# DLRM tower: the last hot lot, the Gram products and the loop border of TensorE's order moved

## The edit

The last hot lot is visited ahead of the first side's fifth transposes, and the first side's products then wait for the copy of that fifth group as well. Both halves of these products stand closer together. The second side's fourth and fifth transposes move across the loop's border to the front of the next step, and ScalarE's copies with them. For the last step, layer 1 is split into its dense part and its pairs part, one side's hidden units share the two bankH banks, and parts of it stand around the last transposes and the second side's products.

```diff
-              ("hot", 0, 3), ("cold", 0, 3), ("cold", 0, 4), ("cold", 1, 0), ("hot", 0, 4), ("cold", 1, 1),
+              ("hot", 0, 3), ("cold", 0, 3), ("hot", 0, 4), ("cold", 0, 4), ("cold", 1, 0), ("cold", 1, 1),
...
         def last_hidden1_at(side, m):
-            if side == 0:
-                return bankH[m % 2][:, m // 2 * P:(m // 2 + 1) * P]
-            g = m % 2 * (S // 2) + m // 2 * (P // S)
-            return gram[:, g:g + P // S, :].rearrange("p g j -> p (g j)")
+            return bankH[m % 2][:, side * SB + m // 2 * P:side * SB + (m // 2 + 1) * P]
...
-                    upto = visits(i).index(("hot", 0, NL - 1) if side == 0 else ("cold", 1, NG - 1))
+                    upto = visits(i).index(("cold", side, NG - 1))
...
-            def last_layer1(i, side):
+            def last_layer1_dense(i, side, units):
+                if side == 0 and units[0] == 0:
                     pe.wait_ge(denseT_ready, i + 1)
                     pe.wait_ge(y_ready, i + 1)
+                for m in units:
+                    nc.tensor.matmul(last_hidden1_at(side, m), wd[:, m * P:(m + 1) * P], denseT[:, side * P:(side + 1) * P],
+                                     start=m < 2, stop=False, skip_group_check=True)
+
+            def last_layer1_pairs(i, side, units):
                 pe.wait_ge(pairsT_ready, i * SIDES + (side + 1))
+                for m in units:
                     if m > 1:
                         pe.wait_ge(last_hid1_ready, side * M1 + (m - 1))
                     for c in range(C):
+                        last = nc.tensor.matmul(last_hidden1_at(side, m), wp[:, c, m * P:(m + 1) * P],
+                                                pairsT[:, c, side * P:(side + 1) * P], start=False, stop=c == C - 1,
+                                                skip_group_check=True)
                     last.then_inc(last_hid1_full, 1)
...
                 b = i - 1
+                if not first:
+                    transpose_group(b, 1, 3)
+                    transpose_group(b, 1, 4)
                 hot_piece(i, 0)
...
+                hot_lot(i, 4)
                 transpose_group(i, 0, 4)
-                transpose_group(i, 1, 0)
-                hot_lot(i, 4)
-                transpose_group(i, 1, 1)
                 if not first:
                     layer2(b, 0, range(M1 // 2))
                 products(i, 0, 0)
                 if not first:
                     layer2(b, 0, range(M1 // 2, M1))
+                transpose_group(i, 1, 0)
+                products(i, 0, 1)
+                transpose_group(i, 1, 1)
+                if not first:
+                    layer2(b, 1, range(M1 // 2))
                 transpose_group(i, 1, 2)
                 if not first:
-                    layer2(b, 1, range(M1 // 2))
-                products(i, 0, 1)
-                if not first:
                     layer2(b, 1, range(M1 // 2, M1))
-                transpose_group(i, 1, 3)
-                transpose_group(i, 1, 4)
...
             last = STEPS - 1
+            last_layer1_dense(last, 0, range(M1))
             last_pairs(last, 0)
+            last_layer1_pairs(last, 0, range(2))
+            transpose_group(last, 1, 3)
+            transpose_group(last, 1, 4)
+            last_layer1_pairs(last, 0, range(2, 3))
             products(last, 1, 0)
             products(last, 1, 1)
-            last_layer1(last, 0)
+            last_layer1_pairs(last, 0, range(3, M1))
+            last_layer2(0)
             last_pairs(last, 1)
-            last_layer2(0)
-            last_layer1(last, 1)
+            last_layer1_dense(last, 1, range(M1))
+            last_layer1_pairs(last, 1, range(M1))
             last_layer2(1)
```

More of the change, by code:

```diff
@@ L382, in last_pairs @@
                 last.then_inc(pairsT_full, 1)
-            def last_layer1(i, side):
-                if side == 0:
+            def last_layer1_dense(i, side, units):
+                if side == 0 and units[0] == 0:
                     pe.wait_ge(denseT_ready, i + 1)
                     pe.wait_ge(y_ready, i + 1)
+                for m in units:
+                    nc.tensor.matmul(last_hidden1_at(side, m), wd[:, m * P:(m + 1) * P], denseT[:, side * P:(side + 1) * P],
+                                     start=m < 2, stop=False, skip_group_check=True)
+            def last_layer1_pairs(i, side, units):
                 pe.wait_ge(pairsT_ready, i * SIDES + (side + 1))
-                b = slice(side * P, (side + 1) * P)
-                for m in range(M1):
+                for m in units:
                     if m > 1:
                         pe.wait_ge(last_hid1_ready, side * M1 + (m - 1))
-                    o, w = last_hidden1_at(side, m), slice(m * P, (m + 1) * P)
-                    nc.tensor.matmul(o, wd[:, w], denseT[:, b], start=True, stop=False)
                     for c in range(C):
-                        last = nc.tensor.matmul(o, wp[:, c, w], pairsT[:, c, b], start=False, stop=c == C - 1)
+                        last = nc.tensor.matmul(last_hidden1_at(side, m), wp[:, c, m * P:(m + 1) * P],
+                                                pairsT[:, c, side * P:(side + 1) * P], start=False, stop=c == C - 1,
+                                                skip_group_check=True)
                     last.then_inc(last_hid1_full, 1)
@@ L520, in hidden1, with last_hidden1 @@
                 last.then_inc(hid1_ready, 1)
-            def last_hidden1(side):
-                for m in range(M1):
+            def last_hidden1(side, units):
+                for m in units:
                     act.wait_ge(last_hid1_full, side * M1 + (m + 1))
@@ L529, in step @@
                 b = i - 1
+                copy_cold(b, 1, 3)
+                copy_cold(b, 1, 4)
                 copy_hot(i, 0)
@@ L543, in step @@
                 copy_dense(i)
+                copy_hot(i, 4)
                 copy_cold(i, 0, 4)
                 copy_cold(i, 1, 0)
-                copy_hot(i, 4)
                 copy_cold(i, 1, 1)
                 copy_cold(i, 1, 2)
-                copy_cold(i, 1, 3)
-                copy_cold(i, 1, 4)
             for h in range(5):
@@ L565, in _ @@
             copy_cold(0, 0, 3)
+            copy_hot(0, 4)
             copy_cold(0, 0, 4)
             copy_cold(0, 1, 0)
-            copy_hot(0, 4)
             copy_cold(0, 1, 1)
             copy_cold(0, 1, 2)
-            copy_cold(0, 1, 3)
-            copy_cold(0, 1, 4)
             copy_dense(0)
@@ L580, in _ @@
             copy_pairs(last, 0)
-            last_hidden1(0)
+            last_hidden1(0, range(2))
+            copy_cold(last, 1, 3)
+            copy_cold(last, 1, 4)
+            last_hidden1(0, range(2, M1))
             copy_pairs(last, 1)
-            last_hidden1(1)
+            last_hidden1(1, range(M1))
         @block.vector
```

## What the kernel has to compute

```python
e = jnp.stack([tbl_0[ids[:, 0]], ..., tbl_25[ids[:, 25]]], axis=1)
combined = jnp.concatenate([dense[:, None, :], e], axis=1)      # 2048 x 27 x 128
interactions = jnp.einsum('bnd,bmd->bnm', combined, combined)
z = jnp.concatenate([dense, interactions[:, triu_i, triu_j]], axis=1)
h = jnp.concatenate([z, dense], axis=1)
h = jnp.maximum(h @ W_top1 + b_top1, 0.0)    # 607 -> 512
h = jnp.maximum(h @ W_top2 + b_top2, 0.0)    # 512 -> 256
y = h @ W_top3                               # 256 -> 1
```

## The kernel as it stood

| what | value |
|---|---|
| median of 3 runs | 372.97 us (371.46 to 377.04) |
| profiled execution, its own time | 376.35 us |
| its span | 374.5 us |
| TensorE matmul busy | 334.3 us (89%) |
| GpSimd busy | 261.2 us (70%) |
| VectorE busy | 222.6 us (59%) |
| ScalarE busy | 155.4 us (41%) |
| a gather (L286), x272 | 957 ns, 3.0 us median from issue to landing |
| Gram matmuls (L339), x4096 | 56.2 us busy |

### One profiled run, no edit

How to read it: one execution, slowest core, us unless ns; L and a number is a source line. 1 busy time by engine, 2 the same in 40 slices (tenths; PEclk the granted TensorE clock), 3 DMA queues, 4 the chain that set the end, 5 groups by cost and what they waited for, 6 DMA issues and landing times.

```text
span 374.5 us, 13367 instructions
## 1 busy us (share of the span) xinstructions
PE 334.3 (89%) x6048; PEld 306.3 (82%) x6048; DVE 222.6 (59%) x271; ACT 155.4 (41%) x246; POOL 261.2 (70%) x280
## 2 busy tenths in 40 slices
PE   0478887999989999999999999999999996999875
PEld 0478776998889978988899989998898875999774
DVE  3979954934669248934597448914795441950321
ACT  3376232654145443554246432643155520454321
POOL 6778777777777777777777777777777777777000
PEclk9998899999999999999999999999999996999999
DMA  6996223322324212322334213331343213111000
GB/s 236 371 367 205 78 74 110 100 79 72 72 92 115 73 49 96 107 84 63 77 112 100 63 56 106 97 92 55 71 128 83 69 50 56 49 56 49 9 4 0
DMA packets 19235, 35.81 MB, mean 96 GB/s; under 512 B 6672, under 2 KB 9104, under 8 KB 19216
## 3 DMA queue, kind: packets, MB, share of 16 engines
q0 software_dynamic: 8704, 17.84, 17.9%
q1 hardware_dynamic: 10512, 17.72, 14.7%
HBM read 35.53 MB, written 0.01 MB: 95 GB/s over the span
## 4 chain that ended last, share of the span: by engine, by line
PE 70%; POOL 11%; issue 9%; ACT 5%; DVE 2%; DMA 2%; SPq 0%; DVEq 0%
PE bankT L308 33%; PE gram L339 12%; POOL rows L286 11%; PE bankH L361 8%; PE bankT L324 6%; PE bankH L370 5%; PE bankH L359 3%; ACT featT L484 2%; ACT featT L496 2%; DVE onehot L608 2%; DMA ids_wide<-in_hot_ids 1%; PE bankT L404 1%; ACT arena L513 1%; PE bankH L397 1%; PE gram L397 1%
## 5 line engine op out<-in xcount | busy, mean ns | idle before, releaser
L286 POOL DMA_INDIRECT rows<-in_tbl,idx x272 | 260.3, 957 | 84.4 <-issue 82.0
L608 DVE TENSOR_TENSOR onehot<-ids_wide,row_no 128x2048 fp32r<-128x2048 int32 (+1 forms) x72 | 170.2, 2402 | 74.6 <-PE bankT L308 69.0
L308 PE MATMUL bankT<-onehot,table_high 128*128 128x256 f32 x608 | 157.7, 297 | 18.5 <-DVE table_low L590 14.1
L308 PE MATMUL bankT<-onehot,table_low 128*128 128x256 f32 x608 | 153.4, 290 | 1.8 <-issue 1.8
L308 PEld LDWEIGHTS bankT<-onehot,table_high 128*128 128x128 f32 x608 | 120.9, 199 | 21.3 <-issue 21.0
L308 PEld LDWEIGHTS bankT<-onehot,table_low 128*128 128x128 f32 x608 | 121.3, 199 | 0.0
L484 ACT COPY featT<-bankT 128x512 f32<-128x512 f32 (+1 forms) x80 | 83.4, 1094 | 40.7 <-PE bankT L324 40.7
L496 ACT COPY featT<-bankT 128x256 f32<-128x256 f32 (+1 forms) x80 | 43.8, 669 | 119.4 <-PE bankT L308 62.2
L339 PEld LDWEIGHTS gram<-featT 128*32 128x32 f32 x4096 | 46.4, 109 | 27.9 <-issue 24.5
L339 PE MATMUL gram<-featT 128*32 128x26 f32 x4096 | 56.2, 195 | 13.7 <-issue 8.9
L614 DVE STREAM_TRANSPOSE arena<-gram 128x832 f32<-128x832 f32 x16 | 16.8, 1047 | 60.2 <-PE gram L339 60.2
(11 more groups left out here) (39 smaller groups left out, 86.3 us busy)
## 6 DMA issues: line engine op xcount, KB each, us to landing
ids_wide<-in_hot_ids SPq DMA_DIRECT2D x32, 256.0 KB, 3.3
rows<-in_tbl,idx POOLq DMA_INDIRECT x272, 3.0
arena<-in_tbl SPq DMA_DIRECT2D x7, 512.0 KB, 6.5
arena<-in_tbl SPq DMA_DIRECT2D x2, 640.0 KB, 6.8
dense_in<-in_dense SPq DMA_DIRECT2D x8, 128.0 KB, 2.4
ids_wide<-in_hot_ids SPq DMA_DIRECT2D x8, 128.0 KB
wp<-in_w_pairs SPq DMA_DIRECT2D x1, 768.0 KB, 6.4
w2s<-in_w SPq DMA_DIRECT2D x1, 512.0 KB, 6.9
```

The source lines that it names most:

```text
L286: nc.gpsimd.indirect_dma_start(rows[side][:, slot, :], None, cold[slot][:, :], bass.IndirectOffsetOnAxis(ap=idx[:, i * SIDES + side, slot: ...
L308: last = nc.tensor.matmul(o, table[h][x][:, c, :], onehot[n % RING][:, at:at + SB], start=not begun, stop=c == CH[h] - 1 and x == 1, skip_ ...
L608: nc.vector.tensor_tensor(made, given, row_no_of(h0, chunks).broadcast_to(shape), ALU.is_equal)\
```

## Timing with the edit

The kernel now needs 5.8% more time.

The changed kernel takes 394.07 us (median of 4 runs, 392.13 to 395.49) against 375.0 us before (4 runs, 371.46 to 377.68): 1.0584 times as long, 95% interval 1.0497 to 1.067. The forecast was 374.0 us, range 369.0 to 379.0.

The account below looks back on a forecast made before the run. TensorE was taken to bound the middle of the run, with the gathers on their own clock to about 348 us. Copies +4, gathers' pace -1 and end -2 gave about +1 us: 374.0 us, range 369.0 to 379.0.

Parts of the forecast that it names:

- The wait for the copies: In each step, one more ScalarE copy ahead of the products: TensorE's hole grows from 0.1 to about 0.6 us, +4 us over eight steps.
- TensorE's losses in the loop move the end: TensorE reaches the last gathered rows a few microseconds behind them, so what it loses in the loop moves the end.
- the gathers would take back 1 us: In the loop, the gathers' pace would have taken about 1 us of the +4 us anyway, counted as -1 us.
- The hole of 2.64 us at the loop's border: Hole at the loop's turn in the profiled execution before: comes and goes, and stays; no term in the sum.
- The way to much slower that had been named: The products' two halves, nearly adjacent, run out of instructions every step, 1 us each: about 381 us; over 2% slower given 0.09.
- The end, forecast at -2 us: Behind the loop: layer 1 fills the copy wait, copies of 0.7 and 0.9 us stand open, instruction holes mostly covered; about -2 us.
- The dense part of layer 1 was taken as free work: At the end, the first side's layer 1 was to fill the wait for the last copies; no size of its own.
- the holes in the code behind the loop: TensorE's 2.04 us without instructions behind the loop: most of it should be covered by longer instructions ahead of the products.

## Looking back

### Why the prediction was wrong

The main cause of the 19.1 us (394.07 against 375.0, ratio 1.0584) is that TensorE, which sets the end, was given three new ways to stand still. The new order within a step (the last lot of small-table products ahead of the first side's last transposes, the Gram products close behind) took 387.03 us alone against 375.83, 11.2 more. About 7 us of this are waits for ScalarE's copies, 8.1 us in its profiled execution and 0.8 before. The rest is put down mainly to holes in the Gram products of the step's second half of samples (its second side), behind the border between two passes of the loop: with the stores of the results out of the loop they went, and 394.11 us became 387.23. The rearranged end, together with the two transpose groups moved across that border, took 383.24 us, 7.4 more, since the last transposes and the products wait there behind layer 1. Only the copies were in the sum, with 4 us.

- **The wait for the copies, said to grow by 0.5 us a step and 4 us in all, was right in kind and in the later steps, and too small in sum.** From the start of a step's last lot of small-table products ("hot" lot) to the first piece of the next step's, a middle step takes 14.94 us after and 13.75 before; 0.55 us of that is transposes that moved in, so 0.64 us is new. The first step has no layer 2 to cover the copies: there the same stretch takes 16.11 us against 13.36, 2.75 more, where 0.5 had been counted. In all TensorE's waits for these copies went from 0.8 to 7.8 us.

- **That TensorE's losses in the loop move the end was right; that the gathers would take back 1 us was not.** The last gather starts at 346.00 us after and at 345.20 before, while the last rows' transposes went from 352.23 to 368.05. With TensorE that far behind the gathers, nothing of its losses was hidden by them.

- **The hole of 2.64 us at the loop's border, which was said to come and go and to stay as it was, was put at nothing without a reason.** It was read in one execution as chance, and not asked for its neighbour. The first side's products, and with them VectorE's pairs and its reading of layer 2's results, now end earlier against the border, so the 1 KB store of those results goes out 1.1 us behind the next step's first hot piece instead of 2.4, and then in most steps a hole opens in the second side's products, some 2.5 us later. Behind the hole at 148.71 us the granted clock falls as well, to 0.65 from 152.39 to 157.30 us. With a store at 2.4, the moment 2.5 us behind it falls into the second hot piece, whose matmuls start 0.12 us apart and not 0.014. In the changed kernel with its loads of ids held back, which by itself gained nothing, taking the stores of the loop's steps 2 to 6 out let the time fall from 394.11 to 387.23 us, and the holes were gone from those steps; where the five stores then went out together, the products ahead of the border trickled for the first time. So the store is shown as the cause of these holes. How much they add to the time is less sure: the six stretches behind the borders in which they fall take 57.94 us with the new order in the step alone, 55.55 in the profiled execution before, which has a long hole itself, and 48.30 in a kernel with only the border moved, which takes the same time as before. By what path a transfer of 8 bytes a partition holds up TensorE is not shown: the profile puts no wait beside the hole. The way to much slower that had been named, the first side's products running out of instructions between their two halves, is not what happened: the gaps in them are 0.03 to 0.08 us in the step from 183.07 us on.

- **The end, forecast at -2 us, cost time.** Two steps failed. The dense part of layer 1 was taken as free work, but it is put into the bank that still holds the step before's results, and it waits for VectorE: 1.7 us after, and with the order in the step left as before and only border and end changed it begins at 350.18 us, 2 us after the last rows are there. The last transposes now stand behind it. In that kernel the products start 10.6 us behind the rows (358.82 against 348.2), with only the border changed 1.1 us (349.32 against 348.22), and the times differ by 9.5 us (383.24 against 373.73). And the holes in the code behind the loop, which were to be covered by longer instructions, grew: 2.09 and 2.47 us after, one of 2.04 before. The Trainium skill, "Runtime: NRT & Kernel Launch", section "Instruction fetch mechanics", says that instructions come in 16 KiB blocks and that a crossing is mostly hidden. Here two such loads lie in the stretch of the two holes, and if the holes are theirs, these were not hidden:

```profile
DMA packets 2, 0.03 MB, mean 7 GB/s; under 512 B 0, under 2 KB 0, under 8 KB 0
...
q8 instruction: 2, 0.03, 3.0%
```

 That view is of the changed kernel's transfers from 370.5 to 375.5 us; it has nothing but the two loads. But the kernel before has two such loads as well from 354 to 360 us, and only one hole there, so that the loads make the holes is not shown.

- **The clock was not in the sum.** The view by stretches of the changed kernel (stretch, us, busy and count of TensorE, its weight loads, VectorE, ScalarE, GpSimd, then the granted clock, the DMA share and GB/s):

```profile
366.00:373.00 7.00, 4.03 (x144) 3.76 (x144) 0.00 (x0) 2.69 (x6) 0.00 (x0) 1.00 0.01 2
373.00:384.00 11.00, 8.01 (x166) 7.16 (x167) 2.75 (x12) 0.85 (x2) 0.00 (x0) 0.69 0.01 3
384.00:388.00 4.00, 4.00 (x28) 3.44 (x27) 0.00 (x0) 1.47 (x4) 0.00 (x0) 1.00 0.00 0
```

 Before, the same view shows full clock from the last transposes to the end:

```profile
352.70:371.00 18.30, 14.43 (x343) 13.19 (x342) 5.26 (x25) 5.13 (x12) 0.00 (x0) 1.00 0.02 3
```

 After, behind the waits and holes, the granted clock is 0.69 over 11 us, a mix of 2.4 and 1.2 GHz, and the first side's layer 2 takes 3.15 us there where the second side's takes 1.74 at full clock. The Trainium skill, "TensorE: Matmul & The Clock Gate", section "What's actually happening", says that the half rate is the default and that activity releases it; the fall after the idle stretch agrees.

- **The border itself had no term in the sum, rightly:** with only the two transpose groups moved across it the kernel took 373.73 us, ratio 1.0001.

### What to carry to other kernels

A hole that the profile calls "issue" need not be chance: list its occurrences over all steps beside what else was issued just before, and a condition may come out that a change of order then meets in every step. Work that is moved into a wait has to be free of waits itself; here the part that was to fill the time waited for a bank and took the last rows' transposes with it. Where the last input arrives at a fixed time, measure the distance from its landing to the first work that needs it: it was 1.1 us in the good order and 10.6 us in the one that was to be better.

### What had not been expected of the hardware

A store of 1 KB, 8 bytes from each partition, costs TensorE up to several microseconds if the small matmuls that start 14 ns apart run about 2.5 us behind it, and hardly anything if they do not: from the loop's step 3 on, the stretch behind the border took 7.71 to 8.52 us in 17 of 17 cases with the later store (1.7 us or more behind the first hot piece), and 8.39 to 14.62 in 16 of 19 with the earlier one (1.1 to 1.3 us). Step 2 is an exception, with 9.07 to 10.26 us behind the later store. The Trainium skill, "DMA: Bandwidth & Descriptors", section "Specifications", says that transfers under 512 bytes are done by reading, changing and writing back. The store is of that kind, but whether this is what holds TensorE no run here shows. The 256 KB load of ids that goes out just behind the store is not the cause: moved 16 us away, it left the time at 394.11 us.
